# Edge loop of a graph kernel: groups taken in waves of a pair, with one gather gate per pair

### What is the reference?

```python
up0 = h0 @ W_up0; up1 = einsum('ncx,cd->ndx', h1, W_up1)            # per node
r = silu(edge_rbf @ M1); r = silu(r @ M2); r = silu(r @ M3)
tpw = (r @ M4).reshape(-1, 4, C)                                    # per edge
x0 = up0[snd]; x1 = up1[snd]                                        # gather by source
m0e = tpw[:, 0] * x0 * sh0[:, None] + tpw[:, 3] * einsum('ecx,ex->ec', x1, sh1) * inv3
m1e = tpw[:, 1][:, :, None] * x0[:, :, None] * sh1[:, None, :] + tpw[:, 2][:, :, None] * x1 * sh0[:, None, None]
msg0 = segment_sum(m0e, rcv, n); msg1 = segment_sum(m1e, rcv, n)    # sum by destination
# then a polynomial of the sums per node, two norms, and x = layernorm(x + ...)
```

### What was edited?

All engines now walk the loop in waves of a pair of groups. In wave w TensorE runs the last layer of pair w+1, the middle layer of pair w+2, the folding of pair w-2, the first layer of pair w+3, and then in turn the sums of pair w-1 and the radial products of pair w. Six layers run ahead of the first wave. The layers' PSUM tile and the sums' PSUM tile are doubled. VectorE takes both groups' products, then two adds, then the one-hot matrices of two groups. ScalarE stages the row numbers of a pair at once, and GpSimd waits once for a pair, for the products of the pair two before and for the row numbers, and then issues eight gathers. Each gather is as before. Parts of the diff are left out below.

```diff
+FIRST_LAYERS = ((0, 0), (1, 0), (2, 0), (0, 1), (1, 1), (0, 2))
+assert len(FIRST_LAYERS) == AHEAD
+
+
+def to_come(w, count):
+
+    return not isinstance(w, int) or w + count < PAIRS
+
+
+def exists(pair, r):
+
+    return not isinstance(pair, int) or pair * 2 + r < USED
+
+
+def layers_before(w):
+
+    return min(w * 3 + AHEAD, PAIRS * 3 - 1) if isinstance(w, int) else w * 3 + AHEAD
+
+
+def bank_of(n, q):
+
+    return n % 2 if isinstance(n, int) else 3 * q % 2
+
+
+def to_be_last(w):
+
+    return isinstance(w, int) and w == PAIRS - 2
+
+
+def last_group(g):
+
+    return isinstance(g, int) and g == USED - 1
+
+
+def run(engine, wave):
+
+    for w in range(4):
+        wave(*divmod(w, 2))
+    with engine.Fori(2, LAST_I - 1) as i:
+        for q in range(2):
+            wave(i, q)
+    for w in range(PAIRS - 4, PAIRS + 2):
+        wave(*divmod(w, 2))
+
+
...
-    idx = sb("idx", [P, U, G], u32)
+    idx = sb("idx", [P, 2, 2 * G], u32)
-    mlp_ps = ctx.enter_context(nc.psum_tensor("mlp_ps", [P, PAIRCOLS], f32))
+    mlp_ps = ctx.enter_context(nc.psum_tensor("mlp_ps", [P, 2, PAIRCOLS], f32))
-    sum_ps = ctx.enter_context(nc.psum_tensor("sum_ps", [P, 512], f32))
+    sum_ps = ctx.enter_context(nc.psum_tensor("sum_ps", [P, 2, F], f32))
-    folded_ps = shared_ps[:, 0:2 * W].rearrange("p (h w) -> p h w", h=2)
+    folded_ps = shared_ps[:, 0:4 * W].rearrange("p (r h w) -> p r h w", r=2, h=2)
...
-                def stage(i, b):
-
-                    nc.scalar.copy(idx[:, b, :], src_all[:, bass.ds((i * U + b) * G, G)]).then_inc(idx_staged, 1)
-
-                def restage(i, b):
-
-                    act.wait_ge(gathered[b], earlier + (i + 1) * (16 * G))
-                    stage(i + 1, b)
-
-                def hidden(i, q, layer):
-                    act.wait_ge(mlp_product, i * 6 + q * 3 + layer + 1)
-                    o = hid[:, layer] if layer < 2 else r3[:, q]
-                    nc.scalar.activation(o, mlp_ps[:, :], ACT.Silu).then_inc(mlp_active, 1)
-
-                def move(i, b):
-                    g = i * U + b
-
-                    act.wait_ge(summed, g + 1)
+                def stage(p, ring):
+
+                    nc.scalar.copy(idx[:, ring, :], src_all[:, bass.ds(p * (2 * G), 2 * G)]).then_inc(idx_staged, 1)
+
+                def hidden(n, bank, layer, pair=None, ring=None):
+
+                    act.wait_ge(mlp_product, n + 1)
+                    if layer == 2 and not first(pair, 2):
+                        act.wait_ge(radial_ready, pair * 2 - 2)
+                    o = hid[:, layer] if layer < 2 else r3[:, ring]
+                    nc.scalar.activation(o, mlp_ps[:, bank, :], ACT.Silu).then_inc(mlp_active, 1)
+
+                def move(g, ring):
+
+                    act.wait_ge(summed, g + 1 if ring or last_group(g) else g + 2)
                     if not first(g, 2):
                         act.wait_ge(folded, g - 1)
-                    nc.scalar.activation(quarters[:, b % 2, :], sum_ps[:, 0:F], ACT.Identity)\
-                      .then_inc(moved, 1)
-
-                def step(i, q, to_hide=True, to_stage=True):
-                    g = i * U + 2 * q
-                    ahead = (i, 1) if q == 0 else (i + 1, 0)
-                    if to_hide:
-                        hidden(*ahead, 0)
-                    if not first(g) and (to_stage or q == 0):
-                        back_i, back_b = preceding(i, 2 * q)
-                        if not (isinstance(back_i, int) and (back_i + 1) * U + back_b >= USED):
-                            restage(back_i, back_b)
-                    if to_hide:
-                        hidden(*ahead, 1)
-                    if not first(g):
-                        move(*preceding(i, 2 * q))
-                    if to_hide:
-                        hidden(*ahead, 2)
-                    if to_stage:
-                        restage(i, 2 * q)
-                    move(i, 2 * q)
-
-                for b in range(U):
-                    stage(0, b)
-                for layer in range(3):
-                    hidden(0, 0, layer)
-                for q in range(2):
-                    step(0, q)
-                with act.Fori(1, LAST_I) as i:
-                    for q in range(2):
-                        step(i, q)
-                step(LAST_I, 0, to_stage=False)
-                step(LAST_I, 1, to_hide=False, to_stage=False)
+                    nc.scalar.activation(quarters[:, ring, :], sum_ps[:, ring, :], ACT.Identity).then_inc(moved, 1)
+
+                def wave(i, q):
+                    w = i * 2 + q
+                    n = layers_before(w)
+                    if not first(w, 2):
+                        for r in range(2):
+                            if exists(w - 2, r):
+                                move((w - 2) * 2 + r, r)
+                    if to_come(w, 1):
+                        hidden(n, bank_of(n, q), 2, w + 1, (q + 1) % 2)
+                    if to_come(w, 2):
+                        hidden(n + 1, (3 * q + 1) % 2, 1)
+                    if not first(w) and to_come(w, 1):
+
+                        for r in range(2):
+                            act.wait_ge(gathered[(2 * q - 2 + r) % U],
+                                        earlier + ((i + 1) if q else i) * (16 * G))
+                        stage(w + 1, (q + 1) % 2)
+                    if to_come(w, 3):
+                        hidden(n + 2, 3 * q % 2, 0)
+
+                for p in range(2):
+                    stage(p, p)
+                for n, (layer, pair) in enumerate(FIRST_LAYERS):
+                    hidden(n, n % 2, layer, pair, pair % 2)
+                run(act, wave)
 
...
-                def gather(b):
-                    for t in range(G):
-                        nc.gpsimd.indirect_dma_start(
-                            out=xg[:, b, t, :], out_offset=None, in_=up_table[:, :],
-                            in_offset=bass.IndirectOffsetOnAxis(ap=idx[:, b, t:t + 1], axis=0))\
-                          .then_inc(gathered[b], 16)
-
-                def regather(i, b):
-
-                    pool.wait_ge(prod_ready, i * U + b - U + 1)
-
-                    pool.wait_ge(idx_staged, i * U + b + 1)
+                def gather(p, q):
+
+                    if not first(p, 2):
+                        pool.wait_ge(prod_ready, p * 2 - 2)
+                    pool.wait_ge(idx_staged, p + 1)
                     pool.sem_inc(gather_gate, 1)
-                    gather(b)
-
-                for b in range(U):
-                    pool.wait_ge(idx_staged, b + 1)
-                    gather(b)
+                    for r in range(2):
+                        if exists(p, r):
+                            for t in range(G):
+                                nc.gpsimd.indirect_dma_start(
+                                    out=xg[:, 2 * q + r, t, :], out_offset=None, in_=up_table[:, :],
+                                    in_offset=bass.IndirectOffsetOnAxis(
+                                        ap=idx[:, q, r * G + t:r * G + t + 1], axis=0))\
+                                  .then_inc(gathered[2 * q + r], 16)
+
+                for q in range(2):
+                    gather(q, q)
                 with pool.Fori(1, LAST_I) as i:
-                    for b in range(U):
-                        regather(i, b)
-                for b in range(USED - LAST_I * U):
-                    regather(LAST_I, b)
+                    for q in range(2):
+                        gather(i * 2 + q, q)
+                for q in range(2):
+                    gather(LAST_I * 2 + q, q)
 
...
-                def step(i, b, ahead=True):
-                    if not first(i * U + b, 2):
-                        add(*preceding(i, b, 2))
-                    if ahead:
-                        onehots(*following(i, b))
-                        harmonics(*following(i, b))
-                    products(i, b)
+                    nc.vector.tensor_tensor(window, folded_ps[:, ring], window, ALU.add).then_inc(added, 1)
+
+                def wave(i, q):
+                    w = i * 2 + q
+                    for r in range(2):
+                        if not first(w) and exists(w - 1, r):
+                            products(w * 2 - 2 + r, (2 * q - 2 + r) % U, (i + 1) if q else i)
+                    for r in range(2):
+                        if not first(w, 2) and exists(w - 2, r):
+                            add((w - 2) * 2 + r, r)
+                    for r in range(2):
+                        if exists(w, r):
+                            onehots(w * 2 + r)
+                            harmonics(w * 2 + r, 2 * q + r)
 
                 nc.vector.tensor_copy(columns_ps, columns[:, :]).then_inc(columns_made, 1)
                 dve.wait_ge(sh_loaded, 16)
                 dve.wait_ge(columns_made, 1)
-                onehots(0, 0)
-                harmonics(0, 0)
-                for b in range(U):
-                    step(0, b)
-                with dve.Fori(1, LAST_I) as i:
```

(195 more changed lines are left out.)

### Where does the old version spend its time?

How to read it: one execution, slowest core, us unless ns; L and a number is a source line. 1 busy time by engine, 2 the same in 40 slices (tenths; PEclk the granted TensorE clock), 3 DMA queues, 4 the chain that set the end, 5 groups by cost and what they waited for, 6 DMA issues and landing times. The chain is left out here.

```text
span 2206.5 us, 58649 instructions
## 1 busy us (share of the span) xinstructions
PE 1930.0 (87%) x19773; PEld 1216.5 (55%) x19773; DVE 1530.8 (69%) x2769; ACT 662.3 (30%) x1659; POOL 1554.3 (70%) x1682
## 2 busy tenths in 40 slices
PE   5998888898888889888888898888889888888795
PEld 4555555565555555555555555555556555555583
DVE  4777767676777666767767676767767777667677
ACT  3222222222222222222222222222223222222378
POOL 4777777777777777777777777777777777777202
PEclk8999999999999999999999999999999999999895
DMA  9333333433333334333333433333343333333103
GB/s 352 113 112 111 111 112 111 141 112 112 111 112 111 112 111 142 111 112 111 112 111 112 141 113 111 112 111 112 111 141 112 112 111 112 111 111 111 45 1 116
DMA packets 99245, 256.35 MB, mean 116 GB/s; under 512 B 31202, under 2 KB 37692, under 8 KB 98588
## 3 DMA queue, kind: packets, MB, share of 16 engines
q0 software_dynamic: 78304, 211.78, 32.9%
q1 hardware_dynamic: 19340, 34.48, 4.8%
q10 hardware_dynamic: 1584, 9.86, 1.1%
HBM read 243.05 MB, written 12.95 MB: 116 GB/s over the span
## 5 line engine op out<-in xcount | busy, mean ns | idle before, releaser
L482 POOL DMA_INDIRECT xg<-up_table,idx x1612 | 1524.1, 945 | 517.5 <-issue 489.5
L637 PE MATMUL sum_ps<-prod,shot 128*32 128x128 f32 (+1 forms) x12896 | 529.9, 305 | 218.5 <-DVE prod L546 214.3
L540 DVE TENSOR_TENSOR prod<-radial_ps,xg 128x512 f32<-128x512 f32 x403 | 278.0, 690 | 465.9 <-DMA xg<-up_table,idx 460.9
L637 PEld LDWEIGHTS sum_ps<-prod,shot 128*32 128x32 f32 x12896 | 419.6, 110 | 261.6 <-DVE prod L546 258.0
L604 PE MATMUL mlp_ps<-hid,wts 128*128 128x512 f32 x808 | 462.1, 654 | 2.9 <-ACT hid L436 2.9
L618 PE MATMUL radial_ps<-m,r 64*128 64x256 f32 x3224 | 462.8, 406 | 0.0
L618 PEld LDWEIGHTS radial_ps<-m,r 64*128 64x128 f32 x3224 | 280.4, 188 | 328.3 <-issue 309.6
L444 ACT ACTIVATE quarters<-sum_ps 128x256 f32<-128x256 f32 x403 | 154.4, 383 | 905.9 <-PE sum_ps L637 905.9
L543 DVE TENSOR_TENSOR prod<-radial_ps,xg 128x768 f32<-128x768 f32 x403 | 381.5, 947 | 0.0
L546 DVE TENSOR_TENSOR prod<-radial_ps,xg 128x768 f32<-128x768 f32 x403 | 381.5, 947 | 0.0
L436 ACT ACTIVATE hid<-mlp_ps 128x512 f32<-128x512 f32 x404 | 241.4, 597 | 429.1 <-PE mlp_ps L604 301.3
(11 more groups left out here) (108 smaller groups left out, 570.8 us busy)
## 6 DMA issues: line engine op xcount, KB each, us to landing
xg<-up_table,idx POOLq DMA_INDIRECT x1612
rbf_t<-in_rbf SPq DMA_DIRECT2D x200, 64.0 KB
xin<-in_x_pairs SPq DMA_DIRECT2D x10, 640.0 KB, 9.0
up_table<-up_out ACTq DMA_DIRECT2D x10, 640.0 KB, 8.0
x_all<-in_x_sets SPq DMA_DIRECT2D x4, 1600.0 KB, 7.1
out<-res SPq DMA_DIRECT2D x48, 128.0 KB, 1.7
sh_all<-in_sh ACTq DMA_DIRECT2D x1, 3232.0 KB, 13.8
dst_i<-in_dst SPq DMA_DIRECT2D x1, 808.0 KB, 6.2
```

Source lines behind the costliest of these rows:

```text
L482: nc.gpsimd.indirect_dma_start(out=xg[:, b, t, :], out_offset=None, in_=up_table[:, :], in_offset=bass.IndirectOffsetOnAxis(ap=idx[:, b, t ...
L540: nc.vector.tensor_tensor(o[:, :, 0:5:4, :], rad[:, :, 0:2 * C].rearrange("p t (s c) -> p t s c", c=C), rows[:, :, 0:C].unsqueeze(2).broad ...
L637: last = nc.tensor.matmul(o, shot[:, b, tile, harmonic, :], terms, start=(tile, harmonic, quarter) in STARTS, stop=(tile, harmonic, quarte ...
```

### How long did it take before?

| | |
|---|---|
| time, median of 3 runs (lowest to highest) | 2209.84 us (2209.78 to 2211.12) |
| the profiled execution: its own time, its span | 2208.27 us, 2206.5 us |
| busy share of the span: TensorE, VectorE, ScalarE, GpSimd | 87%, 69%, 30%, 70% |
| edge loop, 1000 to 1100 us: busy TensorE, VectorE, ScalarE, GpSimd | 88.2, 70.1, 27.3, 75.6 us |
| granted clock of TensorE there; in 60 to 100 us; in 2060 to 2100 us | 1.00; 0.93; 0.79 |
| one gather of GpSimd, and the issue gap before it | 0.95 and 0.30 us |
| starts of gathers in the trace from 999.31 us on | 999.31, 1000.56, 1001.81, 1003.06, 1004.31, ... |
| one layer (two passes of 512 columns) at a granted clock of 1.00 | 1.13 us |
| the radial matmuls of one group at that clock | 1.13 us |

### What happened to the run time?

Change in run time: +0.27%.

The changed kernel took 2216.56 us (median of 13 runs, 2213.41 to 2218.44), the kernel before 2210.56 us beside it (13 runs): a ratio of 1.0027, 95% interval 1.0018 to 1.0036, so 6.0 us or 0.27% slower. The profiled execution of the changed kernel took 2218.11 us, its span is 2216.3 us.

The account below looks back on a forecast made before the run. The prediction took GpSimd's 1612 gathers, 1.25 us each, to bound the edge loop, with a start stall of 4.5 to 7 us never won back. It summed 2209.8 + 5.7 = 2215.5 us, range 2211 to 2224.

Parts of the forecast that it names:

- GpSimd sets the pace: Edge loop: GpSimd's 1612 gathers at 1.25 us each bound it; a better order on TensorE can't save time.
- The needs of a wave: Loop: a wave needs about 8.9 us of TensorE and 7.7 of VectorE, so the 10.0 us per pair hold.
- The loss is a stall of GpSimd at the start: Start: six layers ahead of the first radial product delay the products; GpSimd waits 4.5 to 7 us, never won back.
- The size: Whole kernel: 5.7 us added to 2209.8 us, giving 2215.5 us; slower by over 0.2% was given 0.64.
- The assumed rise of TensorE's clock at some 62 us: Start: a layer takes 2.08 us at the lower clock, 1.13 us from some 62 us on; first radial product ends near 67.
- Staging late: Start: row numbers staged late may add 1 us to GpSimd's wait.
- The tail: End of the kernel: the same chain as before, of last rows, product, sum, fold and add.

### Why was the prediction right, and where its terms were off?

**GpSimd sets the pace: right.** The prediction said that 1612 gathers of 1.25 us, not TensorE, bound the edge loop, and that a better order of the waves would only make slack. In the changed kernel GpSimd is busy 75.63 us of 100 in the loop, as before, with an issue gap of 0.30 us ahead of each gather, also where a wait for products stands before it. TensorE's total busy time fell by 79 us and its wait for products grew by 93 us. With one more layer in every wave, some 219 us of TensorE work, the kernel took 2217.47 instead of 2216.56 us. The needs of a wave were put too high, at 8.9 us of TensorE and 7.7 of VectorE: it is 8.4 and 7.0 us of each 10.0, and the 7.0 stood in the page before (70.1 us of 100). Both lie under 10.0, so the step held.

**GpSimd's busy share misleads here.** The Trainium skill (Perfetto Trace Analysis, Identifying the Most-Contended Engine) says that for GpSimd the occupancy is a fair measure of how near the engine is to its limit. This trace shows an engine at its limit with 75.6% in the loop, because the gap of 0.30 us before each gather is counted idle. What shows the limit is the row of its waits, which names nothing but the issue.

**The loss is a stall of GpSimd at the start: right, and it is the main cause.** The prediction said that the layers put ahead of the first radial matmuls would delay the first products, and that GpSimd, saturated afterwards, would never win that time back. In the changed kernel the first radial matmul runs at 67.02 instead of 57.35 us, the products of the first pair end at 73.98 us, and the gather behind them starts after 6.46 us of idle time. With the radial products of the first two pairs and two stagings of row numbers moved forward in the start alone, that gap is back at 0.30 us and the kernel takes 2212.89 us, 3.7 us less by the medians: its ratio to the kernel before is 1.0006 (0.9997 to 1.0015). With six layers more at the same place the gap is 14.53 us and the time 2227.3 us. Taking the cause away and giving more of it both move the whole kernel. The profiled executions show it most closely. In the five kernels in waves (with the start mended, with a gate for each group, with more work in the loop, as changed, with six layers more) the gaps are 0.30, 2.88, 4.21, 6.46 and 14.53 us, the times 2212.23, 2215.50, 2215.55, 2218.11 and 2226.36 us, and time less gap is 2211.3 to 2212.6 us in all five: each microsecond of gap adds about one to the whole.

**The size: 5.7 us of slowdown forecast, 6.0 measured, and that they lie so close is in part luck.** The products were expected to end at 72 to 75 us and ended at 73.98. Two things were left out, and in the stall they nearly cancel: the 0.9 us from the end of the products to the start of the gather, and a start of the gathers that came 0.8 us later, so that GpSimd could have gone on only at 68.7 us and not at 67.8. It went on at 74.87 us, which is 6.2 us lost in the profiled execution. The assumed rise of TensorE's clock at some 62 us was wrong there: it came between 69 and 70 us, so nearly the whole start ran at 1.2 GHz, 2.0 us a layer instead of 1.1. The page before already spoke against 62 us: a mean granted clock of 0.93 over 60 to 100 us puts the rise of that execution near 66 us. In the profiles of the other four kernels in waves it came at about 61, 64.5, 64.6 and 75 us. The stall follows it: with the same start code, the profile of the kernel with more work in its loop has a gap of 4.21 us, with the clock up between 64 and 65 us, against 6.46 us. The changed kernel's timed runs spread over 5.0 us, and their recorded mean clocks fit this: the five slowest runs (2218.11 to 2218.44 us) have 0.972 or 0.973, the two fastest (2213.41 and 2213.88 us) 0.976 and 0.978, and with the start mended the slower runs have no lower clock than the faster. This is a correlation; a mean over the run doesn't say when the clock rose.

**Staging late was not a cost of its own.** The prediction gave it up to 1 us. In the changed kernel the row numbers were staged at 72.93 us and the products ended at 73.98 us, so the products ended the wait. But the staging lies only 1.05 us ahead of that end: with the gate split by group, the row numbers became what held the gather, and that kernel took 2215.98 us, within the scatter of the changed kernel. So earlier products alone would have met the staging next, and the start that removed the stall had moved both. The single gate for a pair, by itself, is a small part: about 1.4 us of the stall, as an estimate from that trace.

**The tail: right.** From the start of the last gather to the start of the last add it is 9.90 us before and 10.18 us after.

**What stays open.** The two profiles differ by 9.8 us in span, the timed medians by 6.0. The profiled execution of the kernel before, 2208.27 us, was quicker than any of its timed runs. Some 1.7 us of the profiles' difference is gathers and gaps that are about 1 ns longer each, 0.8 us a later first gather, 0.3 us the tail, and 1.5 us lies behind the last add, in code that the change leaves alone. All five kernels in waves show the last of these, 1.5 to 2.9 us, the one with the stall removed 2.5 us. TensorE's granted clock goes with it. These are the 10 us that begin 5.2 us behind the last add, in the kernel before, the changed kernel and the one with the stall removed; the granted clock is the third figure from the end:

```profile
2076.80:2086.80 10.00, 7.75 (x58) 5.81 (x56) 8.43 (x24) 5.42 (x12) 0.00 (x0) 0.85 0.00 0
2085.10:2095.10 10.00, 7.35 (x45) 5.46 (x42) 7.61 (x21) 4.97 (x9) 0.00 (x0) 0.74 0.00 0
2078.20:2088.20 10.00, 6.60 (x40) 4.88 (x37) 7.45 (x20) 4.85 (x9) 0.00 (x0) 0.67 0.00 0
```

In the other three kernels in waves it is 0.67 as well, with more of the next 10 us at 1.2 GHz too. The kernel before has one profile, so whether the waves bring this about or that execution was lucky isn't shown. With the stall removed, 2.0 us remain in the medians, with an interval of -0.7 to 3.3 us, which this part and the later first gather (0.8 to 1.8 us in the five) could fill.

### What carries over to other kernels?

When one engine is saturated through a long loop, as GpSimd was here, every microsecond in which it idles at the start is added to the whole, and a microsecond won on another engine in the loop is worth nothing. A deeper software pipeline has to be filled first: order its prologue by what releases the saturated engine's first buffers (here the radial matmuls, the products and the staging of row numbers), and put the look-ahead work behind that. Look at the waits of the engine that sets the pace, not at its busy share.

### What was not expected of the hardware?

TensorE's granted clock stayed at 1.2 GHz for long stretches of unbroken work: in the kernel with six more layers it was 0.50 from the first matmul of the loop, at about 47 us, to about 75 us, with the stretch from 57.9 us on busy throughout. In the kernel with the radial products moved forward it was at 2.4 GHz by 62 us. And in the loop with more work the mean granted clock was 0.83 in single stretches of 10 us with TensorE fully busy, so a part of each ran at 1.2 GHz, where the changed kernel shows 1.00 over 100 us.
